# Softmax tiles: DMA transposes in place of TensorE's, powers of two on GpSimd, 8 of 16 roundings on VectorE

### What does this kernel compute?

```python
attn = jnp.einsum('bhnd,bhmd->bhnm', q, k) * attn_scale
attn, a_scale = fq_act(attn)            # 8-bit levels
# log_int_softmax
x_int = x / sf
x_int = x_int - x_int.max(axis=-1, keepdims=True)
# _int_exp: x_int = qf * x0_int + r
exp_int = floor(((r * (r + b_int) + c_int)) * 2.0 ** (n - qf))
exp_sum = exp_int.sum(axis=-1, keepdims=True)
softmax_out = jnp.round(exp_sum / exp_int)
rounds = round_ln(jnp.maximum(softmax_out, 1.0))
attn = jnp.where(rounds >= 16, 0.0, 2.0 ** (-jnp.clip(rounds, 0.0, 15.0)))
out = jnp.einsum('bhnm,bhmd->bhnd', attn, v)
```

### What does the change do?

The transpose on TensorE goes; SyncE issues a transposing DMA from `rmu` (4 buffers instead of 2) to a new SBUF tile `trb` (4 buffers), and VectorE masks `trb` in place three steps after the tile's bits were made. The power of two is made by GpSimd. VectorE rounds the 8 odd tiles of 16, ScalarE the 8 even ones. The last exponential of ScalarE no longer takes a bias column; the factor moves into the scale of the copy of the sums. GpSimd also issues the loads of the stage buffers. In the other stages the semaphores of the statistics are shared (`s_stat`, `s_red`) instead of made anew in each.

```diff
@@ -739,7 +735,7 @@
                     two(FLAG, T2, 0.5, None, ALU.is_lt, ALU.bypass)
                     two(T4, T4, s(T2), s(FLAG), ALU.add, ALU.add)
                     two(KAPPA, T4, 1.0, None, ALU.mult, ALU.bypass)
-                    two(FLAG, FLAG, 15.0, None, ALU.mult, ALU.bypass)
+                    two(FLAG, FLAG, -UNSCALE, UNSCALE, ALU.mult, ALU.add)
                     two(T4, M_, 1024.0, LEVELS, ALU.mult, ALU.add)
                     two(SQB, T4, s(BHALF), None, ALU.subtract, ALU.bypass)
                     ch.link(v.tensor_scalar(mident[:, :], ident[:, :], s(M_), None, ALU.mult))
@@ -765,11 +761,11 @@
             esum = [sb6(f"esum{k}", [P, 2], F32) for k in range(4)]
             lnp = [sb6(f"lnp{k}", [P, N], F32) for k in range(2)]
             rat = [sb6(f"rat{k}", [P, N], U16) for k in range(2)]
-            rmu = [sb6(f"rmu{k}", [P, N], BF16) for k in range(2)]
-            wT2 = [sb6(f"wT2{k}", [P, TPB, P], U16) for k in range(2)]
+            rmu = [sb6(f"rmu{k}", [P, N], BF16) for k in range(4)]
+            RT = 4
+            trb = [sb6(f"trb{k}", [P, TPB, P], BF16) for k in range(RT)]
             scp = [ps6(f"scp{k}", [P, N]) for k in range(2)]
             rem = ps6("rem", [P, N])
-            trp = ps6("trp", [P, TPB, P], BF16)
             avp = ps6("avp", [P, TPB, HD])
             s_ld = [sem6(f"s2_loaded{k}") for k in range(2)]
             s_st = sem6("s2_v_staged")
@@ -787,7 +783,7 @@
             s_ln = sem6("s2_logs")
             s_r = sem6("s2_ratios")
             s_rmu = sem6("s2_ratio_bits")
-            s_tr = sem6("s2_transposed")
+            s_tr = [sem6(f"s2_transposed{k}") for k in range(RT)]
             s_w = sem6("s2_weights")
             s_av = sem6("s2_av")
             s_avf = sem6("s2_av_copied")
@@ -820,8 +816,16 @@
                 return (n - lag) % 2
-            LVL, HLV, POW, REM, EXP_, LOG, RATIO, BITS, TRN, WGT, SUM, COPY = 0, 1, 2, 2, 2, 3, 4, 5, 7, 7, 9, 10
-            ON_VECTOR = (2, 5, 8, 11, 14)
+            LVL, HLV, POW, REM, EXP_, LOG, RATIO, BITS, TRN, WGT, SUM, COPY = 0, 1, 2, 2, 2, 3, 4, 5, 5, 8, 9, 10
+            ON_VECTOR = (1, 3, 5, 7, 9, 11, 13, 15)
+
+            def wait_moved(eng, i, n, lag, back):
+
+                m = n - lag - back
+                i, m = (i, m) if m >= 0 else (i - 1, m + GRP)
+                if isinstance(i, int) and i < 0:
+                    return
+                eng.wait_ge(s_tr[m % RT], (i * (GRP // RT) + m // RT + 1) * 16)
             def wait_rounded(eng, i, n, lag):
@@ -836,34 +840,72 @@
             with nc.Block() as block:
                 @block.sync
                 def _(sp):
-                    for u in range(2):
-                        sp.dma_start(stage[u][:, :, :], qk_scr[u, :, :, :]).then_inc(s_ld[u], 16)
-                    with sp.Fori(1, BH // 2) as i:
-                        for u in range(2):
-
-                            sp.wait_ge(s_sc, i * GRP + (u - 1) * TPB)
-                            sp.dma_start(stage[u][:, :, :], qk_scr[ds(i * 2 + u, 1), :, :, :]
-                                         .rearrange("a p k n -> p (a k) n")).then_inc(s_ld[u], 16)
+                    def step(i, n, on):
+                        if on(TRN):
+                            m = (n - TRN) % GRP
+                            sp.wait_ge(s_rmu, tile(i, n, TRN) + 1)
+                            sp.sem_inc(s_seen, 1)
+
+                            wait_from(sp, s_av, tile(i, n, TRN) - RT + 1)
+                            sp.sem_inc(s_seen, 1)
+                            sp.dma_start_transpose(trb[m % RT][:, :, :], rmu[m % 4][:, :]).then_inc(s_tr[m % RT], 16)
+                    pipelined(step, sp, TRN)
                 @block.gpsimd
                 def _(g):
                     def put_bias(u, bh):
                         g.tensor_copy(nbst[u][:, :], nbias[:, ds(bh * TPB, TPB)]).then_inc(s_nb, 1)
+                    def refill(i, u):
+
+                        g.wait_ge(s_sc, i * GRP + (u - 1) * TPB)
+                        g.dma_start(stage[u][:, :, :], qk_scr[ds(i * 2 + u, 1), :, :, :]
+                                    .rearrange("a p k n -> p (a k) n")).then_inc(s_ld[u], 16)
+
+                        g.wait_ge(s_lev, i * GRP + (u - 1) * TPB)
+                        put_bias(u, i * 2 + u)
+
+                    def revalue(i, u):
+
+                        g.wait_ge(s_av, i * GRP + (u - 1) * TPB)
+                        put_v(u, i * 2 + u)
+
                     def put_v(u, bh):
                         g.tensor_copy(vst[u][:, :, :].rearrange("p a d -> p (a d)"),
                                       vall[:, ds(bh, 1), :, :].rearrange("p h a d -> p (h a d)")).then_inc(s_st, 1)
                     for u in range(2):
+                        g.dma_start(stage[u][:, :, :], qk_scr[u, :, :, :]).then_inc(s_ld[u], 16)
+                    for u in range(2):
                         put_bias(u, u)
                         put_v(u, u)
-                    with g.Fori(1, BH // 2) as i:
-                        for u in range(2):
-
-                            g.wait_ge(s_lev, i * GRP + (u - 1) * TPB)
-                            put_bias(u, i * 2 + u)
-
-                            g.wait_ge(s_av, i * GRP + (u - 1) * TPB)
-                            put_v(u, i * 2 + u)
+                    def powers(i, n):
+                        m = (n - HLV) % GRP
+                        g.wait_ge(s_hv, tile(i, n, HLV) + 1)
+
+                        wait_from(g, s_e, tile(i, n, HLV) - 1)
+                        g.sem_inc(s_seen, 1)
+                        g.tensor_scalar(pw2[m % 2][:, :], halv[m % 4][:, :], -128.0, 128.0 * (127 + 1024), ALU.mult,
+                                        ALU.add).then_inc(s_p, 1)
+                    def body(i, n, last=False):
+                        powers(i, n)
+                        if n == 2:
+                            refill(i, 1)
+                        if n == 3:
+                            revalue(i, 0)
+                        if n == 10 and not last:
+                            refill(i + 1, 0)
+                        if n == 11:
+                            revalue(i, 1)
+                    for n in range(1, GRP):
+                        powers(0, n)
+                        if n == 10:
+                            refill(1, 0)
+                    with g.Fori(1, ITER - 1) as i:
+                        for n in range(GRP):
+                            body(i, n)
+                    for n in range(GRP):
+                        body(ITER - 1, n, True)
+                    powers(ITER, 0)
                 @block.tensor
                 def _(pe):
@@ -888,14 +930,6 @@
                                 ins = pe.matmul(scp[n % 2][:, c * 512:(c + 1) * 512], stage[u][:, 0, t * P:(t + 1) * P],
                                                 stage[u][:, 1, c * 512:(c + 1) * 512], start=True, stop=True)
                             ins.then_inc(s_sc, 1)
-                        if on(TRN):
-                            m = (n - TRN) % GRP
-                            pe.wait_ge(s_rmu, tile(i, n, TRN) + 1)
-
-                            wait_from(pe, s_w, tile(i, n, TRN))
-                            for q in range(TPB):
-                                ins = pe.transpose(trp[:, q, :], rmu[m % 2][:, q * P:(q + 1) * P], identb[:, :])
-                            ins.then_inc(s_tr, 1)
                         if on(SUM):
                             m = (n - SUM) % GRP
                             u, t = divmod(m, TPB)
@@ -905,7 +939,7 @@
                                 wait_from(pe, s_avf, head(i, n, SUM))
                             for q in range(TPB):
-                                ins = pe.matmul(avp[:, t, :], wT2[m % 2][:, q, :].bitcast(BF16), vst[u][:, q, :],
+                                ins = pe.matmul(avp[:, t, :], trb[m % RT][:, q, :], vst[u][:, q, :],
                                                 start=(q == 0), stop=(q == TPB - 1))
                             ins.then_inc(s_av, 1)
                     pipelined(step, pe, SUM)
@@ -926,8 +960,8 @@
                             wait_from(act, s_rmu, tile(i, n, RATIO) - 1)
-                            act.activation(rat[m2(n, RATIO)][:, :], lnp[m2(n, RATIO)][:, :], ACT.Exp, scale=-1.0,
-                                           bias=s(FLAG)).then_inc(s_r, 1)
+                            act.activation(rat[m2(n, RATIO)][:, :], lnp[m2(n, RATIO)][:, :], ACT.Exp,
+                                           scale=-1.0).then_inc(s_r, 1)
                         m = (n - LVL) % GRP
                         if on(LVL) and m not in ON_VECTOR:
                             u, t = divmod(m, TPB)
@@ -956,14 +990,7 @@
                         if on(COPY) and (n - COPY) % TPB == TPB - 1:
                             v.wait_ge(s_av, tile(i, n, COPY) + 1)
                             v.tensor_scalar(av[:, ds(head(i, n, COPY), 1), :, :].rearrange("p a b c -> p (a b) c"),
```

(71 more changed lines are left out.)

### What did one profiled run look like?

How to read it: one execution, slowest core, us unless ns; L and a number is a source line. 1 busy time by engine, 2 the same in 40 slices (tenths; PEclk the granted TensorE clock), 3 DMA queues, 4 the chain that set the end, 5 groups by cost and what they waited for, 6 DMA issues and landing times. The chain is left out here.

```text
span 5769.5 us, 93018 instructions
## 1 busy us (share of the span) xinstructions
PE 4319.6 (75%) x23438; PEld 1947.8 (34%) x23439; DVE 4906.2 (85%) x12198; ACT 3782.9 (66%) x4355; POOL 727.0 (13%) x853
## 2 busy tenths in 40 slices
PE   1167677777768888778888888888888842699999
PEld 0022000000013333333333333333333321686678
DVE  4682899999989999999999999999999977534555
ACT  1136344444459999999999999999999922211111
POOL 6300222222200000000000000000000000260035
PEclk9986555555557777777777777777777755699999
DMA  3202000000000000000000000000000002422233
GB/s 61 38 3 38 9 6 6 6 6 6 6 4 2 2 2 2 2 2 2 2 2 2 2 2 2 2 2 2 2 2 2 1 1 62 144 77 70 76 94 100
DMA packets 103351, 123.43 MB, mean 21 GB/s; under 512 B 17473, under 2 KB 90274, under 8 KB 103010
## 3 DMA queue, kind: packets, MB, share of 16 engines
q1 hardware_dynamic: 84866, 85.01, 5.3%
q0 software_dynamic: 18432, 37.77, 2.8%
HBM read 64.52 MB, written 58.20 MB: 21 GB/s over the span
## 5 line engine op out<-in xcount | busy, mean ns | idle before, releaser
L989 DVE SCALAR_TENSOR_TENSOR ex<-sq,sc,pw 128x1024 f32<-128x1024 f32 x768 | 980.4, 1277 | 19.1 <-ACT sq L922 18.5
L626 PE MATMUL sps<-kpair,st 16*128 16x512 f16 x1536 | 780.1, 616 | 283.3 <-DVE rx L657 268.2
L878 PE MATMUL rem<-lev,ident 128*128 128x512 f16 x1536 | 764.2, 498 | 215.1 <-ACT sq L922 129.4
L947 ACT ACTIVATE lnp<-ex,esum 128x1024 f32<-128x1024 f32 x768 | 894.0, 1164 | 0.0
L929 ACT ACTIVATE rat<-lnp,sc 128x1024 uint16<-128x1024 f32 x768 | 892.3, 1162 | 0.1
L922 ACT ACTIVATE sq<-rem,sc 128x1024 f32<-128x1024 f32 x768 | 863.6, 1125 | 7.0 <-PE rem L879 6.7
L897 PE MATMUL trp<-identb,rmu 128*128 128x128 bf16 x6144 | 615.2, 260 | 331.1 <-DVE wT L1008 328.0
L640 ACT ACTIVATE dab<-sps 128x512 f32<-128x512 f32 x768 | 458.5, 597 | 605.0 <-PE sps L626 605.0
L879 PE MATMUL rem<-halv,mident 128*128 128x512 f16 x1536 | 791.7, 515 | 0.0
L897 PEld LDWEIGHTS trp<-identb,rmu 128*128 128x128 bf16 x6144 | 463.0, 116 | 833.8 <-DVE rmu L997 593.2
L888 PE MATMUL scp<-st 16*128 16x512 f16 x1536 | 632.7, 503 | 26.7 <-DMA st<-qk_scr 26.7
(11 more groups left out here) (260 smaller groups left out, 5740.0 us busy)
## 6 DMA issues: line engine op xcount, KB each, us to landing
xs_scr<-zero SPq DMA_DIRECT2D x17, 768.0 KB, 6.7
xr<-xs_scr SPq DMA_DIRECT2D x136, 96.0 KB, 1.9
ys_scr<-yo SPq DMA_DIRECT2D x136, 96.0 KB, 1.6
st<-qk_scr SPq DMA_DIRECT2D x192, 64.0 KB, 2.0
qk_scr<-qk SPq DMA_DIRECT2D x128, 48.0 KB, 1.7
x_scr<-xT SPq DMA_DIRECT2D x16, 384.0 KB, 3.5
xT<-x_scr SPq DMA_DIRECT2D x16, 384.0 KB, 4.1
out_h<-h SPq DMA_DIRECT2D x16, 384.0 KB, 2.8
```

Source lines behind the costliest of these rows:

```text
L626: ins = pe.matmul(sps[n % 4][:, c, :], stage[u][:, 0, n * P:(n + 1) * P], kpair[u][:, c, :], start=True, stop=True)
L878: pe.matmul(rem[:, cs], ident16[:, :], lev[m % 4][:, cs], start=True, stop=False)
L947: act.activation(lnp[m % 2][:, :], ex[m % 2][:, :], ACT.Ln, scale=esum[m % 4][:, 1:2]).then_inc(s_ln, 1)
L989: v.scalar_tensor_tensor(out=ex[m % 2][:, :], in0=sq[m % 2][:, :], scalar=s(KAPPA), in1=pw2[m % 2][:, :].bitcast(BF16), op0=ALU.add, op1=A ...
```

### How fast was the old version?

| | |
|---|---|
| median of 3 runs | 5778.9 us (5778.72 to 5780.14) |
| the profiled execution's own time | 5771.27 us |
| its span | 5769.5 us |
| busy over the span: TensorE, VectorE, ScalarE, GpSimd | 75%, 85%, 66%, 13% |
| mean granted TensorE clock | 0.724 of full speed |
| stretch of 500 us within the stage: VectorE, ScalarE | busy 497.42 us, 500.00 us |

### What was expected?

ScalarE was to bound the softmax stage at about 3.64 us a tile, gaining 0.21 us a tile, 158 us in all, less 30 us allowed for GpSimd and VectorE interfering: 5650 us, 80% between 5590 and 5890.

### Did it help?

The edit cost 1.9% of the run time.

The changed kernel takes 5886.27 us (median of 4 runs, 5885.98 to 5887.9) against 5778.81 us before: a ratio of 1.0189, with a 95% interval of 1.0171 to 1.0206. It is slower by 107 us. The span of the profiled execution is 5884.7 us.

The account below looks back on a forecast made before the run.

Parts of the forecast that it names:

- both engines were full, so only what leaves both shortens the kernel: Softmax stage: ScalarE 500.00 and VectorE 497.42 of 500 us; only work leaving both full engines shortens 3.85 us a tile.
- the mask at the price of an SBUF instruction: VectorE's mask, reading SBUF instead of PSUM, should cost what `pw` costs: 0.42 us instead of 0.67, 0.25 less.
- the power at about 1.0 us on GpSimd: GpSimd's cast takes 0.95 ns an element in a partition, so a power of two should take about 1.0 us.
- the transposing DMA has time enough: The transposing DMA has three steps, over 9 us, to land; taken to be enough, though no row prices it.
- has 0.16 us a tile to lose before it bounds; I allow 0.04 us beyond that: VectorE beside GpSimd's work: 0.16 us a tile of room before VectorE bounds, then 0.04 us a tile lost, 30 us.
- the collision: GpSimd and VectorE get into each other's way; 0.04 us a tile allowed beyond VectorE's 0.16 us of room.
- the way to the other side: Tiles without VectorE rounding: GpSimd's power shuts VectorE out, 0.45 us a tile, 5845 us; slower by over 0.2%: 0.38.
- VectorE at 3.48 us a tile without the collision: VectorE per tile: power leaves (0.42 us), mask 0.25 less, 3/16 of roundings adds 0.25; less overlap, about 3.48 us.
- the rival: GpSimd shuts VectorE out in half the tiles: VectorE needs 3.93 us, kernel 5845 us; slower by over 0.2%: 0.38.
- nothing counted for the bias column: ScalarE's last exponential: no gain counted for the missing bias column in ScalarE's 3.64 us a tile.

### Why was the prediction wrong?

**The main cause.** The kernel became slower (5886.3 us against 5778.8 before) because in half of the steps GpSimd's powers of two and VectorE's instructions take turns instead of running side by side, and VectorE is the full engine. The power takes 1.04 us when it runs beside VectorE's rounding out of PSUM. In the steps without a rounding it starts beside the multiply-and-sum of `ex`, takes up to 1.88 us, and the instruction behind `ex`, which makes the bits `rmu`, takes 1.26 us instead of 0.42. That is 0.84 us in half of the tiles, 0.43 us a tile. With the powers given back to VectorE and the rest of the change kept, the kernel took 5724.0 us; with the powers left out altogether, 5596.7 us; with nothing but the powers moved to GpSimd, 6021.8 us. So GpSimd's powers cost the changed kernel 290 us, 162 us more than making them on VectorE, though GpSimd was busy for only 43% of the stage and no instruction is listed as waiting for it.

The Trainium skill, page "SBUF — State Buffer", section "Who interferes with whom", says that VectorE and GpSimd share one pair of SBUF ports as an exclusive lock held for a whole instruction, that a VectorE instruction with two SBUF inputs contends with a GpSimd instruction that reads SBUF, and that a single-source one such as `tensor_scalar` in its two-port modes does too. The traces agree: beside `ex` (two SBUF inputs) the power takes 1.83 to 1.88 us instead of 1.04, `rmu` (16-bit, SBUF to SBUF) behind it takes 1.26 us instead of 0.42, and the rounding, whose input is in PSUM, ran beside a power of 1.04 us without delay (1.34 us, as before). That it is the place of the inputs that decides was not tried by itself: no run changed it with the order kept.

**Right: both engines were full, so only what leaves both shortens the kernel.** With the DMA transposes alone, and 0.26 us a tile off VectorE's mask, the kernel took 5778.5 us, a ratio of 1.0001, with ScalarE busy 500.00 of 500 us.

**Right: the mask at the price of an SBUF instruction, and the power at about 1.0 us on GpSimd.** The mask was put at 0.42 us and took 0.41 (0.67 before); an undisturbed power took 1.04 us.

**Right: the transposing DMA has time enough.** It lands in 3.1 us, where over 9 us were allowed. The same section of the Trainium skill says that DMA never contends with a compute engine. The run with the DMA transposes alone agrees: its `ex` took 1281 ns and its `rmu` 423 ns, where they took 1277 and 425 ns before.

**Wrong, the step that failed: VectorE "has 0.16 us a tile to lose before it bounds; I allow 0.04 us beyond that".** With this ScalarE was to be the limit and the kernel to become faster, 5650 us. The collision was foreseen, from a GpSimd copy of 8 elements that took 0.65 us on the average beside a full VectorE, but was sized at 0.20 us a tile in all. It took 0.43 us, and VectorE stayed the limit. The larger number stood in the same text: the way to the other side was told with its place (the steps without a rounding), its size (0.45 us a tile) and its time, 5845 us, and was held to be the less likely. The order of VectorE's instructions decides it. GpSimd's power is released by `halv`, and what VectorE does next, without a pause, is either a rounding out of PSUM or `ex`; in the second case there is nothing for GpSimd to hide behind.

**Wrong by a smaller term: VectorE at 3.48 us a tile without the collision.** The changed kernel's 3.99 us less the collision's 0.43 leave 3.56. The single durations did fall as foretold, by about 0.42 us in all. But before the change the power stood between the levels `lev` and the quotient `halv` that reads them (start and duration in us):

```profile
3003.12 0.48 DVE L1017 TENSOR_SCALAR lev<-a,sc 128x1024 f16<-128x1024 int16 x1
3003.51 0.42 DVE L965 TENSOR_SCALAR pw<-halv 128x1024 int16<-128x1024 f16 x1
3003.84 0.54 DVE L972 TENSOR_SCALAR halv<-lev,sc 128x1024 f16<-128x1024 f16 x1
```

There `halv` starts 0.72 us after `lev`. In the changed kernel, without the power between them, it starts 0.51 to 0.52 us after `lev`, where another instruction starts 0.39 to 0.40 us after it; 20.7 us of idle time in 2200 us stand before `halv`. So taking the power away freed about 0.2 us and not the 0.33 us from its start to that of `halv`. With the powers given back to VectorE a tile took 3.79 us, 3.46 without the power's 0.33, which is near the 3.48 that was foretold. The 0.43 and the 3.56 make the changed kernel's 3.99, where the rival had 3.93; that is why it ended 41 us above the rival's 5845 us. That `halv` is late because it reads what `lev` has just written was read from the timelines, and not tried by itself.

**Wrong without effect: nothing counted for the bias column.** The exponential took 1.05 us without it and 1.15 to 1.16 with it, so ScalarE was relieved of 0.1 us a tile on top of the roundings. The prediction made ScalarE the limit at 3.64 us; VectorE was the limit, at 3.99, and ScalarE was busy for 454 of 500 us, with 200.4 us of idle time in 2200 before its squares. So the 0.1 us could not shorten this kernel.

### What carries over to other kernels?

Before work is moved from VectorE to GpSimd, look at what VectorE runs in the time that the moved instruction will need: beside an instruction that reads PSUM it was free, beside one with two SBUF inputs it cost VectorE 0.84 us, twice what the work had cost on VectorE (0.42 us). An engine that is busy for 43% of a stage, and that no other is listed as waiting for, can still be what slows it, and the sign is an untouched instruction on the full engine with two durations. Judge a change of several parts by the parts: here the transposes, roundings and bias column together gained 55 us, and having the powers on GpSimd cost 162 us.

### What did the runs show of the hardware that was not expected?

- A column operand of ScalarE has a price. The exponential over 128 x 1024 took 1147 ns with its bias in a column and 1047 ns without, in two kernels with the same DMA transposes (the lines below). The Trainium skill, page "ScalarE: Activation LUTs", section "What ACT_TABLE_LOAD costs", puts each such pointer operand at about 93 ns; the 100 ns here agree.

```profile
L957 ACT ACTIVATE rat<-lnp,sc 128x1024 uint16<-128x1024 f32 x570 | 653.7, 1147 | 0.0
L963 ACT ACTIVATE rat<-lnp 128x1024 uint16<-128x1024 f32 x551 | 576.9, 1047 | 0.0
```

- The wait of either engine shows as duration and not as idle time: in the changed kernel `rmu` has 0.0 us of idle time before it and a mean of 851 ns. The list of waits shows nothing of the collision, only the durations do.
- Without its transposes TensorE was granted 0.50 in every stretch of the stage, in place of 0.72 to 0.75 before, in all four kernels run with DMA transposes. Before the change it also made the transposes in this stage (2871 matmuls in 500 us, where the changed kernel has 1753). Its matmuls of 512 columns became slower (from 498 to 621 ns on the average for the first of the remainder), and the kernel with the DMA transposes alone was not slower for it.
